# Last batch's memory sums over three engines, and score units behind each half of a tile's products

**Trace summary.** One profiled execution on the slowest core, in us unless ns is written; L12 is line 12 of the kernel. 1 busy time (PEld: TensorE's weight loads), 2 busy tenths in 40 slices (PEclk: granted clock), 3 DMA queues, 4 the chain that ended last, 5 costly groups with the idle time before them and its releaser, 6 DMA issues.

```text
span 1244.6 us, 22036 instructions
## 1 busy us (share of the span) xinstructions
PE 1225.4 (98%) x8074; PEld 858.9 (69%) x8074; DVE 820.9 (66%) x1943; ACT 602.3 (48%) x938; POOL 371.5 (30%) x551
## 2 busy tenths in 40 slices
PE   9999999999999998999999999999989999999999
PEld 7988888888888865444444444444436999888997
DVE  6655665665565489899999889899943444444442
ACT  6455352625253230666767667766666223332222
POOL 3243342423231420223222222223223223332223
PEclk9999999999999998999999999999999999999999
DMA  9021120202020475756665555564011111111100
GB/s 305 1 85 35 52 65 22 68 17 86 5 81 18 103 157 75 109 103 99 99 101 113 87 90 89 94 103 73 22 62 48 47 54 35 49 38 37 49 18 17
DMA packets 85939, 87.44 MB, mean 70 GB/s; under 512 B 16444, under 2 KB 68668, under 8 KB 85564
## 3 DMA queue, kind: packets, MB, share of 16 engines
q1 hardware_dynamic: 85640, 86.01, 32.0%
q10 hardware_dynamic: 192, 0.02, 0.0%
HBM read 51.75 MB, written 33.84 MB: 69 GB/s over the span
## 4 chain that ended last, share of the span: by engine, by line
PE 91%; DVE 4%; ACT 2%; issue 2%; DMA 1%; SPq 1%; POOL 1%; POOLq 0%; ACTq 0%; DVEq 0%
PE big L537 27%; PE bank L566 15%; PE bank L537 12%; PE bank L1785 12%; PE bank L1751 11%; PE big L1770 11%; DVE part_mx L1463 2%; PE bank L497 1%; PE bank L1748 1%; DVE X L1390 1%; ACT PT L1208 1%; DMA Vg<-v_groups 1%; PE bank L1793 0%; SPq L828 0%; PE big L518 0%
## 5 line engine op out<-in xcount | busy, mean ns | idle before, releaser
L1208 ACT ACTIVATE PT<-big 128x1024 f32<-128x1024 f32 (+3 forms) x384 | 296.7, 810 | 173.1 <-PE big L1770 171.6
L1463 DVE TENSOR_REDUCE part_mx<-bank 128x1 f32<-128x512 f32 (+2 forms) x518 | 328.1, 684 | 37.9 <-PE bank L1751 37.3
L602 ACT ACTIVATE silu<-big 128x512 f32<-128x512 f32 x127 | 75.9, 598 | 270.5 <-PE big L537 252.7
L1751 PE MATMUL bank<-K,Q 96*128 96x128 bf16 (+2 forms) x1280 | 199.3, 265 | 3.3 <-DVE part_mx L1463 2.4
L1770 PE MATMUL big<-Q,K 99*128 99x512 bf16 (+3 forms) x768 | 189.1, 330 | 3.6 <-ACT PT L1208 3.5
L1029 POOL TENSOR_SCALAR_AFFINE_SELECT PT<-PT 128x256 f32<-128x256 f32 x256 | 103.3, 407 | 293.6 <-ACT PT L1208 290.2
L1751 PEld LDWEIGHTS bank<-K,Q 96*128 96x128 bf16 x1280 | 98.2, 98 | 116.8 <-DVE part_mx L1463 50.6
L1785 PE MATMUL bank<-PT,Vg 128*32 128x512 f32 (+3 forms) x1536 | 164.5, 500 | 0.6 <-POOL PT L1029 0.2
L566 PE MATMUL bank<-wd_h,gT_h 128*128 128x256 f32 x512 | 147.2, 288 | 0.4 <-POOL gT_l L689 0.4
L566 PE MATMUL bank<-wd_h,gT_l 128*128 128x256 f32 x512 | 144.3, 282 | 0.0
L566 PE MATMUL bank<-wd_l,gT_h 128*128 128x256 f32 x512 | 144.1, 281 | 0.0
(11 more groups left out here) (238 smaller groups left out, 2132.4 us busy)
## 6 DMA issues: line engine op xcount, KB each, us to landing
Q<-q_parts SPq DMA_DIRECT2D x192, 64.0 KB, 4.9
K<-k_parts SPq DMA_DIRECT2D x96, 128.0 KB, 5.2
v_groups<-va SPq DMA_DIRECT2D x32, 256.0 KB, 2.4
Vg<-v_groups SPq DMA_DIRECT2D x16, 512.0 KB, 7.9
o_groups<-Osb SPq DMA_DIRECT2D x32, 256.0 KB, 2.3
o_in<-o_groups SPq DMA_DIRECT2D x128, 32.0 KB, 1.8
o_in<-o_sums SPq DMA_DIRECT2D x128, 32.0 KB, 1.8
X<-in_x SPq DMA_DIRECT2D x7, 512.0 KB, 9.5
```

Source lines behind the costliest of these rows:

```text
L602: act.activation(silu[:, j % 2, :], up_bank(f, c, j)[0], ACT.Silu).then_inc(f.silu_done.sem, 1)
L1208: act.activation(PT[:, h0:h0 + 2, 0:w], st[:, :, 0:w], ACT.Exp, scale=SCALE).then_inc(p_done.sem, 1)
L1463: dve.tensor_reduce(part_mx[:, g % 2, col:col + (nh - 1) * CT + 1:CT, slot], s, AX.X, ALU.max).then_inc(ring_free.sem, 1)
L1751: last = pe.matmul(s[:, j * nk * P:(j + 1) * nk * P], Q[g][0:PARTS, qt // CT, h0 + j, qt % CT * P:(qt % CT + 1) * P], K[g][0:PARTS, h0 + j ...
```

**Timings so far.**

| what | value |
|---|---|
| time, median of 3 runs | 1246.53 us (1243.11 to 1246.83) |
| profiled execution: its own time, span | 1246.3 us, 1244.6 us |
| busy share of the span: TensorE, VectorE, ScalarE, Pool | 98%, 66%, 48%, 30% |
| TensorE's share of the chain that ended last | 91% |
| VectorE, multiply-add of 128x256 from PSUM (L1390) | 484 ns, 128 of them |
| VectorE, maxima of 128x512 (L1463) | 684 ns |
| ScalarE, copy of 128x256 from PSUM (L1141) | 383 ns |
| Pool, addition or subtraction of 128x512 (L689) | 1292 ns |
| ScalarE's issue of a transfer of maxima (L746) | 0.51 to 0.60 us |

**Reference program.**

```python
def _retrieve(q, memories, memory_norms):
    sigma_q = elu_plus_one(q)
    a_mem = jnp.einsum('bsd,mde->mbse', sigma_q, memories)        # 4 memories
    raw = jnp.einsum('bsd,md->mbs', sigma_q, memory_norms)
    per_mem = a_mem / jnp.clip(raw, EPS, None)[..., None]
    rel = raw.mean(axis=-1)
    w = jax.nn.softmax(rel, axis=0)
    return jnp.einsum('mbse,mb->bse', per_mem, w)

# attention block: causal attention with 16 heads of 16, and the memory, mixed by a gate
g = jax.nn.sigmoid(gate)
out = g * _retrieve(q, memories, memory_norms) + (1.0 - g) * _local_causal_attention(q, k, v)
x = x + out @ w_o.T
```

**Patch.** VectorE adds two of the four products of a tile of the last batch; ScalarE scales the other two into the buffer `silu`, and Pool adds these to X. Of the START list two steps stand behind each half of a tile's products (four a tile), where three stood behind each tile; four steps are left for the end instead of twelve. The transfers of the first half of the first maxima move from ScalarE's queue to SyncE's, and SyncE's loads of group 2 wait for the products instead of the sums.

```diff
--- before.py
+++ after.py
@@ -240,6 +240,15 @@
 START = numbered([_START], -len(_START))[0]
 
 
+def beside_half(t, hf):
+
+    at = 4 * EARLY + (2 * t + hf) * 2
+    return START[at:at + 2]
+
+
+REST = START[4 * EARLY + 4 * BT:]
+
+
 def ring_bank(n):
     return (n if n >= 0 else n + PER_BATCH) % RING
 
@@ -434,6 +443,7 @@
         rel_ready, rexp_done, rmax_done = Tally(sem("rel_ready")), Tally(sem("rexp_done")), Tally(sem("rmax_done"))
         am_ready, am_done = Tally(sem("am_ready")), Tally(sem("am_done"), 2)
         am_step = sem("am_step")
+        scaled_done, sum_step, sum_done = Tally(sem("scaled_done")), sem("sum_step"), Tally(sem("sum_done"), 2)
 
         stack_in = [Tally(sem(f"stack_in{g}"), 0, 16 * 19) for g in range(GROUPS)]
         k_ones = [sem(f"k_ones{g}") for g in range(GROUPS)]
@@ -726,6 +736,9 @@
             if b == B - 2:
                 return tail_bank[2:4] if t == CT + 1 else tail_bank[0:2]
             return tail_bank[2 - 2 * (t % 2):4 - 2 * (t % 2)]
+
+        def scaled(t, m):
+            return silu[:, t % 2, m % 2 * D:(m % 2 + 1) * D]
 
         def down_bank(t):
             return main_bank[3 - t % 2][:, 0:D]
@@ -911,7 +924,8 @@
                         sp.wait_ge(ffn2.ol.sem, ffn2.ol.after(DK - 1))
                         load_o(0, 1)
 
-            sp.wait_ge(am_done.sem, am_done.after(2 * B * BT - 1))
+            max_rows(sp, 0, 0, 0)
+            sp.wait_ge(am_ready.sem, am_ready.after(2 * B * BT - 1))
             load(0, 2)
             ones_rows(2)
             ones_rows(3)
@@ -1041,9 +1055,28 @@
                         elif step == "begin" and a[0] == 2:
                             pool_rstd(pool, ln_f, CHUNKS)
 
-            for step, a, n in START:
-                if step == "maxrows":
-                    core_maxrows(0, *a, ring_done(0, n))
+            def memory_sum(t):
+
+                tile = X[:, (B - 1) * BT + t, :]
+                pool.wait_ge(am_done.sem, am_done.after(((B - 1) * BT + t) * 2 + 1))
+                pool.wait_ge(scaled_done.sem, scaled_done.after(2 * t + 1))
+                apart(pool)
+                pool.tensor_tensor(tile, tile, scaled(t, 2), ALU.add).then_inc(sum_step, 1)
+                pool.wait_ge(sum_step, t + 1)
+                pool.tensor_tensor(tile, tile, scaled(t, 3), ALU.add).then_inc(sum_done.sem, 1)
+
+            def start(steps):
+                for step, a, n in steps:
+                    if step == "maxrows":
+                        core_maxrows(0, *a, ring_done(0, n))
+
+            sum_done.give(pool)
+            start(START[:4 * EARLY])
+            for t in range(BT):
+                memory_sum(t)
+                start(beside_half(t, 0))
+                start(beside_half(t, 1))
+            start(REST)
             causal(0, 0, 0)
             causal(0, 0, 1)
             for b in range(B):
@@ -1193,6 +1226,18 @@
             norms_T(LAST)
             memory_softmax(B - 1)
 
+            def memory_scale(t):
+
+                act.wait_ge(am_ready.sem, am_ready.after(((B - 1) * BT + t) * 2 + 1))
+                act.wait_ge(sum_done.sem, sum_done.after(t - 2))
+                for m in (2, 3):
+                    act.activation(scaled(t, m), mem_bank(B - 1, t)[1][:, m % 2 * D:(m % 2 + 1) * D], ACT.Copy,
+                                   scale=coef[:, t, m:m + 1]).then_inc(scaled_done.sem, 1)
+
+            act.wait_ge(ffn1.d_ready.sem, ffn1.d_ready.after(CHUNKS * CT - 1))
+            act.wait_ge(raw_step, B * RAW)
+            for t in range(BT):
+                memory_scale(t)
 
             p_done.give(act)
             o_out.give(act)
@@ -1224,9 +1269,8 @@
                             act.wait_ge(O_out[qc].sem, O_out[qc].after(G - 1))
                             act.activation(Osb[:, qc, :], bank[2][:, :], ACT.Copy).then_inc(o_out.sem, 1)
 
-            max_rows(act, 0, 0, 0)
             max_rows(act, 0, 0, 1)
-            act.wait_ge(am_done.sem, am_done.after(2 * B * BT - 1))
+            act.wait_ge(sum_done.sem, sum_done.after(BT - 1))
             exps(0, 0, 0)
             exps(0, 0, 1)
             for b in range(B):
@@ -1396,6 +1440,17 @@
                     else:
                         last.then_inc(am_step, 1)
                         dve.wait_ge(am_step, (b * BT + t) * 2 + (m // 2 + 1))
+
+            def memory_add_half(t):
+
+                at = mem_bank(B - 1, t)[0]
+                tile = X[:, (B - 1) * BT + t, :]
+                dve.wait_ge(am_ready.sem, am_ready.after(((B - 1) * BT + t) * 2))
+                dve.scalar_tensor_tensor(tile, at[:, 0:D], coef[:, t, 0:1], tile, ALU.mult,
+                                         ALU.add).then_inc(am_step, 1)
+                dve.wait_ge(am_step, (B - 1) * BT * 2 + t + 1)
+                dve.scalar_tensor_tensor(tile, at[:, D:2 * D], coef[:, t, 1:2], tile, ALU.mult,
+                                         ALU.add).then_inc(am_done.sem, 2)
 
             dve_stats(dve, ln_f, 0, 0)
             dve_norm(dve, ln_f, 0, 0)
@@ -1498,6 +1553,7 @@
                                 dve_proj_div(dve, ffn2, 0)
                                 dve_proj_lo(dve, ffn2, 0)
                             elif a[0] == 1:
+                                dve.wait_ge(sum_done.sem, sum_done.after(BT - 1))
                                 dve_residual(dve, ffn2, 0, 0, 1.0)
                                 dve.wait_ge(ffn2.x_done.sem, ffn2.x_done.after(CT - 1))
                                 dve_stats(dve, ln_f, CHUNKS, 0)
@@ -1533,9 +1589,10 @@
             start(START[3 * EARLY:4 * EARLY])
             memory_weights(B - 1)
             for t in range(BT):
-                memory_add(B - 1, t)
-                start(START[(4 + t) * EARLY:(5 + t) * EARLY])
-            start(START[(4 + BT) * EARLY:])
+                memory_add_half(t)
+                start(beside_half(t, 0))
+                start(beside_half(t, 1))
+            start(REST)
             dve.wait_ge(mask_f_ok, 2)
             for b in range(B):
                 core_turn(b, b == B - 1)
@@ -1615,6 +1672,11 @@
                 for hf in range(2):
                     products(pe, at[hf], sig, mwo, lambda a, k: a[:, k, t * P:(t + 1) * P],
                              lambda a, k: a[:, k, hf * CW:(hf + 1) * CW], DK).then_inc(am_ready.sem, 1)
+
+            def memory_half(t, hf):
+
+                products(pe, mem_bank(B - 1, t)[hf], sig, mwo, lambda a, k: a[:, k, t * P:(t + 1) * P],
+                         lambda a, k: a[:, k, hf * CW:(hf + 1) * CW], DK).then_inc(am_ready.sem, 1)
 
             def added(b, t):
                 pe.wait_ge(am_done.sem, am_done.after((b * BT + t) * 2 + 1))
@@ -1723,8 +1785,12 @@
                         pe.wait_ge(raw_step, B * RAW - 3)
                     elif t > 1:
                         added(B - 1, t - 2)
-                    memory_tile(B - 1, t)
-                    start(START[(4 + t) * EARLY:(5 + t) * EARLY])
+                    memory_half(t, 0)
+                    start(beside_half(t, 0))
+                    if t > 1:
+                        pe.wait_ge(scaled_done.sem, scaled_done.after(2 * (t - 2) + 1))
+                    memory_half(t, 1)
+                    start(beside_half(t, 1))
 
 
             pv_done.give(pe)
@@ -1826,8 +1892,9 @@
 
 
             tail(start)
+            start(REST)
             pe.wait_ge(am_done.sem, am_done.after(2 * B * BT - 1))
-            start(START[(4 + BT) * EARLY:])
+            pe.wait_ge(scaled_done.sem, scaled_done.after(2 * BT - 1))
             scores2(0, 0, 0, 0)
             scores2(0, 0, 0, 1)
             for b in range(B):
```

**Outcome.** Run time stayed within half a per cent, down by 0.3%.

With the change the kernel takes 1243.09 us (median; 1241.13 to 1244.33) against 1246.83 us before (1243.11 to 1248.53): a ratio of 0.997, with a 95% interval of 0.9963 to 0.9977. Each kernel ran 20 times, and that is 3.7 us less. The profiled execution took 1241.75 us with a span of 1240.0 us, 4.6 us under that of before.

The account below looks back on a forecast made before the run. VectorE bounds the last batch's tiles before, TensorE after. First exponential 2.2 us earlier; with the clock's effect, 1 us won with a fall, 6 without, 3.3 in the mean: 1243.2 us, between 1239 and 1247.5.

Parts of the forecast that it names:

- VectorE as the limit before, TensorE after: Last batch's tiles: VectorE paces 3.75 us a tile; without two multiply-adds it needs some 3.4 us, TensorE about 4.1 us.
- The first exponential 2.2 us earlier: Start of attention after the last batch's tiles: first exponential near 493.3 us instead of 495.46 us.
- two slow steps from scores to products: TensorE, each last-batch tile: switching from scores to products takes 0.42 instead of 0.23 us, now twice a tile.
- What held it at the end: Before the first exponential: last scaling (0.8 us), Pool's two additions (1.4 us), its split of maxima and issuing transfers come first.
- The clock worth some 4 us, with even odds: TensorE behind the last tile: closing its 2.24 us gap returns some 4 us unless the clock falls; about even odds.
- The feared fall: TensorE idles about 2 us for the first exponentials and its clock may fall there, leaving 1 us won instead of 6.
- All of it reaches the end: Attention after the first exponential: TensorE is full behind it, so the 2.2 us won should reach the kernel's end.

**Why the prediction was right, and where its steps were off.**

The kernel was forecast at 1243.2 us and took 1243.09 us. The direction and the cause were as forecast. So close an agreement is luck: one win was forecast too small, one too large, the clock fell more often and at a lower price than assumed, and a loss was not foreseen.

**VectorE as the limit before, TensorE after: right.** The prediction said that four multiply-adds and three maxima hold a tile at 3.75 us, and that with two of the adds moved away TensorE would set the pace. In the trace after, VectorE waits 0.2 to 0.35 us for TensorE's products at six of the eight tiles, and the chain that ended last, which ran through VectorE's adds and maxima before, runs through the products. VectorE's relief is the main cause of the gain: with the sums shared and the units left where they were, the kernel took 1241.20 us, 5.4 us less than before, while the units placed behind each half, with VectorE still adding everything (two products ahead of each pair of units), took 1245.96 us, 1.6 us less.

**The first exponential 2.2 us earlier: right in kind, too small.** The tile was put at 4.1 us on TensorE, with 0.19 us extra for each of two slow steps from scores to products. From the first product of the memory tiles (456.66 us) to the end of the last (about 488.05 us) eight tiles took 31.4 us, so 3.9 us each with the masks, which the prediction had added on top. The slow steps are the term that was too large: in the chain of the kernel after, the six products of a half take 1.38 to 1.44 us and its two units 0.44 to 0.46 us, some 3.7 us a tile without a mask, with nothing left over for a slow step. Counted from the first coefficient operation, the first exponential came 3.9 us earlier. What held it at the end was as forecast: the last scaling, Pool's two additions, Pool's split of the maxima and the issue of the transfers took 4.25 us from the last product to the exponential.

**The clock worth some 4 us, with even odds: right in kind, size and odds wrong.** The prediction had read that TensorE idled 2.24 us behind VectorE and then had half its clock, expected about 4 us back if the gap closed, and feared a new fall at the wait for the first exponentials: 1 us won with that fall, 6 us without, 3.3 us in the mean (3.5 us at odds that are quite even). In the profile of the change the clock stayed at 1.00, and the stretch from the first exponential to the first copy of attention's sums shrank from 11.84 to 9.45 us: 2.4 us. That this is the clock and not the sums is shown by the kernel before with idle TensorE filled by products that nobody reads: its first exponential came no earlier, the stretch was 9.45 us too, and it took 1243.78 us, 2.9 us less than before.

The feared fall is real as well: in a variant of the change that only issues some transfers earlier, the same wait of 1.69 us was followed by a granted clock of 0.50 and the stretch took 12.47 us. The Trainium skill, in "TensorE: Matmul & The Clock Gate", section "What's actually happening", has the clock at half or full by how busy the engine has recently been. The traces show these two levels, 0.50 and 1.00, and both behind waits of one length, so the length of this wait alone does not decide.

A fall is the rule and not an even chance. Of the changed kernel's 20 executions, 16 had a mean granted clock of 0.996 or 0.997, and the variant just named, with that fall and a short one earlier, had 0.996. Where the clock fell in those 16 is not on record. But a fall cost little: the 16 took 1243.17 us in the median and the four others 1241.64 us, so the win was 3.7 and 5.2 us, not 1 and 6 us. An explanation that fits, and that no trace of the changed kernel shows: the fall costs 3.0 us (12.47 instead of 9.45 us), but it also delays TensorE past the wait of 1.69 us described next. How much of the gain is clock can be told only roughly. Two executions of the kernel before that had 0.999 took 1242.88 and 1243.35 us, 1.1 to 2.2 us more than the changed kernel's four with 0.999 or 1.000; the rest of the 3.7 us goes with the clock.

**All of it reaches the end: the step that failed.** The prediction took it that what is won ahead of attention stays won, because TensorE is full behind it. In the profile 1.5 us were given back 26 us later. The row maxima of the second group of heads travel behind the loads of the third and fourth groups, which start when the last memory products end; with the change that is 1.9 us later than the loads started before, while the scores that want the maxima are due 5.5 us earlier. The transfer landed at 520.1 us, and TensorE had stood idle for 1.69 us. Issued ahead of the fourth group's loads, the same transfers landed in under 3 us, by 507.5 us, long before these scores are due. With the sums alone the loads started at 485.28 us and there was no wait either.

That the placing of the units adds nothing to the shared sums has two reasons. Where the clock does not fall, the wait just told takes back what the placing won: the first exponential came at 492.30 us with the whole change and at 493.96 us with the sums alone, but the changed kernel's four executions with a mean clock of 0.999 or 1.000 took 1241.13 to 1241.78 us, and all five with the sums alone, which had such a clock, 1239.75 to 1241.71 us. The rest of the 1.9 us between the medians goes with the falls of the other 16. Why the placing brings these is argued only: with the units used up early, TensorE waits longer for the first exponential (1.69 us against 0.77 us with the sums alone). The intervals of the two kernels (0.9963 to 0.9977 and 0.9943 to 0.9970) overlap a little, so that the placing costs time is likely and not settled.

**What to carry to other kernels.**

When an engine that sets the pace is relieved, ask three things: which engine is next and by how little, which gap of TensorE closes (a gap of 2.2 us cost 2.4 us more behind it), and which transfers are now wanted earlier than they can land. Much of a gain can be clock alone; a filled gap in the old kernel is a cheap way to find out. One profile shows one clock, so compare it with the mean clock of all executions before taking it for the usual one. Where two engines hand banks to each other, the order of their steps has to match: with the units placed behind each half and VectorE adding everything, an unmatched order took 8.3 us more than the kernel before, and a matched one 1.6 us less.

**What was not expected of the hardware.**

A transfer of 4 KB issued behind large loads took 11.1 us to land, from SyncE's queue and from ScalarE's alike, and 2.9 us when issued ahead of the second set of loads. The same wait of TensorE of 1.69 us was followed by a full clock in one profiled execution and by half the clock in another. In the kernel before, an idle time of 2.24 us ahead of 487.08 us was followed by 0.50 of the clock from 488 us on. Pool's addition of 128x256 took 0.73 us and ScalarE's scaled copy from PSUM 0.47 us, of use for handing VectorE's 0.48 us multiply-adds to others where these idle.
